# Second product with 512 moving columns, its low parts added by GpSimd, three early adj rows, edge steps placed anew

### What does this kernel compute?

```python
# x: (2048, 512) f32, adj: (2048, 2048) f32 of 0 and 1, with ones on the diagonal
# layer 1: attention over the few pairs (sub, obj) that are edges of adj; every row's default factor comes from adj
scores[:, sub, obj] = (q[sub] * k[obj]).sum(-1) / sqrt(64)
scores = where(adj == 0, -inf, scores); scores[:, i, i] = 1e-7
x1 = layernorm(x + (softmax(scores, axis=2).sum(0) / 8) @ x)
# layer 2: M = (adj + adj.T) / 2 + I, deg = M.sum(1), dinv = deg ** -0.5
norm = dinv[:, None] * M * dinv[None, :]
y = adj @ norm                       # the second product: own rows of adj times M
out = layernorm(x1 + y @ x1)         # the third product
```

### What does the change do?

- A matmul of the second product takes the high and the low own rows of one block together: 512 moving columns in place of twice 256. High and low sums then lie beside each other in one PSUM bank and are no longer added by the accumulation.
- ScalarE writes the high part of the result from the first half of the bank as before (`high_y`) and then also the scaled second half (`y_of_low`, f32). VectorE writes what the high part left over (`rest_y`, f32). GpSimd adds the two into the low part (`low_y`).
- `EARLY` is 3 in place of 4.
- The edge steps stand at other places of the second product; `select_y(0, 14)`, `score_rows` and `slot_degrees` come after its last block.
- VectorE's `own_low` is made in four steps with `attended(0)` and `attended(1)` between them; the order of `low_v`, `low_w`, `high_v` and `high_w` is changed.

```diff
         rows_in = [place(at * K, [P, N], f32) for at in (128, 136, 144, 152, 176)]
+        y_rest = place(16 * K, [P, 8, OWN], f32)
+        y_of_low = place(24 * K, [P, 8, OWN], f32)
         yT = place(160 * K, [P, NB, 2, OWN], f16)
...
         s_y, s_yhi, s_ylo = sem("own_rows_times_M"), sem("y_hi"), sem("y_lo")
+        s_yrest, s_yoflow = sem("y_beyond_hi"), sem("y_of_low_own_rows")
         s_mm3, s_stats3 = sem("result_product"), sem("moments3")
...
         TURNS = [(b, h) for b in range(TURNED) for h in range(2)]
-        EARLY, LAST = 4, 2
+        EARLY, LAST = 3, 2
         SYM_ORDER = [(b, 0) for b in LOADED[:EARLY]] + TURNS + [(b, 1) for b in LOADED[:EARLY]]
...
         KEPT_BY_DVE, HIGH_BY_DVE = 8, 2
-        SUM_BANK, SLOT_BANK, PREFIX_BANK, CORR_BANK, SELECT_BANK, OUT_BANKS = 5, 5, 4, 7, 6, (0, 1, 2)
+        SUM_BANK, SLOT_BANK, PREFIX_BANK, CORR_BANK, SELECT_BANK, OUT_BANKS = 5, 5, 4, 6, 7, (0, 1, 2)
 
...
                 sp.dma_start(w_in[:, k], w.rearrange("(k p) d -> p k d", p=P)).then_inc(s_w, 16)
-            sp.wait_ge(s_sum, 8)
-            for k, b in enumerate((bk, bq)):
-                sp.dma_start(bias[:, k], b.partition_broadcast(P)).then_inc(s_bias, 16)
             for b in range(NB):
...
                 sp.dma_start(acc_rows[b], acc[:, b]).then_inc(s_accst, 16)
+            for k, b in enumerate((bk, bq)):
+                sp.dma_start(bias[:, k], b.partition_broadcast(P)).then_inc(s_bias, 16)
             sp.wait_ge(s_norm3_act, 1)
...
 
+            def low_y(k):
+                pool.wait_ge(s_yrest, k + 1)
+                pool.wait_ge(s_yoflow, k + 1)
+                G.tensor_tensor(yT[:, k, 1], y_rest[:, k % 8], y_of_low[:, k % 8], ALU.add).then_inc(s_ylo, 1)
+
+            for k in range(11):
+                low_y(k)
             pool.wait_ge(s_slotidx, 1)
...
                                     bass.IndirectOffsetOnAxis(ap=subI, axis=0)).then_inc(s_accslot, 16)
+            for k in range(11, NB):
+                low_y(k)
+
             def general_path():
...
                 if first == 0:
-                    pe.wait_ge(s_top, 1)
+                    pe.wait_ge(s_edgelo, 2)
                     pe.wait_ge(s_atslot, 1)
...
                 elif first == 0:
-                    pe.wait_ge(s_ylo, k - 3)
+                    pe.wait_ge(s_yrest, k - 3)
+                    pe.wait_ge(s_yoflow, k - 3)
                 for j in range(first, end):
...
                         pe.wait_ge(s_symdiag, j + 1)
-                    for part in range(2):
-                        r = nc.tensor.matmul(ps[:, y_bank(k), 0:OWN], sym8[:, j, k * P:(k + 1) * P], own[:, j, part],
-                                             start=(j == part == 0), stop=(j == NB - 1 and part == 1 and k >= OB))
+                    r = nc.tensor.matmul(ps[:, y_bank(k), :], sym8[:, j, k * P:(k + 1) * P], own[:, j].rearrange("p a i -> p (a i)"),
+                                         start=j == 0, stop=(j == NB - 1 and k >= OB))
                 if end == NB and k < OB:
...
                 times_m(k, q * QUARTER, (q + 1) * QUARTER)
-                if (k, q) == (10, 1):
+                if (k, q) == (9, 3):
                     prefix()
...
                     fill()
-                elif (k, q) == (11, 3):
+                elif (k, q) == (11, 2):
                     pair_rows()
-                elif (k, q) == (13, 0):
+                elif (k, q) == (13, 2):
                     transpose_edges()
-                elif (k, q) == (13, 3):
+                elif (k, q) == (14, 2):
                     project()
-                elif (k, q) == (15, 1):
-                    score_rows()
-                    slot_degrees()
-                elif (k, q) == (15, 3):
-                    select_y(0, 14)
 
...
             pe.wait_ge(s_ylo, NB - 3)
-            product(0, range(0, 4), parts[0][1], 0)
+            select_y(0, 14)
+            score_rows()
+            slot_degrees()
+            product(0, range(0, 8), parts[0][1], 0)
             row_sums()
             select_y(14, NB)
-            product(0, range(4, 12), parts[0][1], 0)
+            product(0, range(8, 12), parts[0][1], 0)
             corrections()
...
                 A.activation(yT[:, k, 0], ps[:, y_bank(k), 0:OWN], ACT.Copy, scale=yscale[:, k:k + 1]).then_inc(s_yhi, 1)
+                if k >= 8:
+                    act.wait_ge(s_ylo, k - 7)
+                A.activation(y_of_low[:, k % 8], ps[:, y_bank(k), OWN:2 * OWN], ACT.Copy, scale=yscale[:, k:k + 1]).then_inc(s_yoflow, 1)
 
...
             high_y(4)
+            for b in range(4):
+                high_v(b)
+            high_y(5)
             high_w()
-            high_y(5)
-            for k in range(6, 13):
-                high_v(2 * k - 12)
-                high_v(2 * k - 11)
+            high_y(6)
+            high_v(4)
+            high_v(5)
+            high_y(7)
+            for k in range(8, 13):
+                high_v(2 * k - 10)
+                high_v(2 * k - 9)
                 high_y(k)
...
             edges_found = act.value_load(count[0:1, 0:1], min_val=0, max_val=E + OVER * EP)
+            high_y(13)
             high_edges()
-            high_v(14)
-            high_y(13)
-            high_v(15)
             for k in range(14, NB):
...
 
-            for b, half in SYM_ORDER[0:4]:
+            for b, half in SYM_ORDER[0:EARLY]:
                 add_symmetric(b, half)
...
                 keep(n)
-            for b, half in SYM_ORDER[4:14]:
+            for b, half in SYM_ORDER[EARLY:2 * EARLY + 6]:
                 add_symmetric(b, half)
...
             link(V.tensor_reduce(colsum, csum, AX.X, ALU.add))
-            for b, half in SYM_ORDER[14:]:
+            for b, half in SYM_ORDER[2 * EARLY + 6:]:
                 add_symmetric(b, half)
...
             link(V.scalar_tensor_tensor(dlo, dinv, OS, dhi, ALU.mult, ALU.subtract))
-            for b in range(0, NB, 4):
+            def own_low(g):
+                b = 4 * g
                 V.tensor_tensor(own[:, b:b + 4, 1], adjT8[:, b:b + 4, 0:OWN], deep(dlo[:, b:b + 4], OWN), ALU.mult).then_inc(s_ownlo, 1)
-            link(V.tensor_scalar(root_os, root[:, 0:OB], OS, None, ALU.mult))
-            for k in range(OB):
-                V.tensor_scalar(on_diag[:, k, 0], ident32, root_os[:, k:k + 1], None, ALU.mult).then_inc(s_ondiag, 1)
-                dve.wait_ge(s_ondiag, 2 * k + 1)
-                V.scalar_tensor_tensor(on_diag[:, k, 1], ident32, root_os[:, k:k + 1], on_diag[:, k, 0],
-                                       ALU.mult, ALU.subtract).then_inc(s_ondiag, 1)
+
+            def on_diagonal():
+                link(V.tensor_scalar(root_os, root[:, 0:OB], OS, None, ALU.mult))
+                for k in range(OB):
+                    V.tensor_scalar(on_diag[:, k, 0], ident32, root_os[:, k:k + 1], None, ALU.mult).then_inc(s_ondiag, 1)
+                    dve.wait_ge(s_ondiag, 2 * k + 1)
+                    V.scalar_tensor_tensor(on_diag[:, k, 1], ident32, root_os[:, k:k + 1], on_diag[:, k, 0],
+                                           ALU.mult, ALU.subtract).then_inc(s_ondiag, 1)
+
+            own_low(0)
+            own_low(1)
             V.tensor_copy(node16[:, :, 0], degm).then_inc(s_degm, 1)
...
 
-            def low_y(k):
+            def rest_y(k):
                 dve.wait_ge(s_yhi, k + 1)
-                V.scalar_tensor_tensor(yT[:, k, 1], ps[:, y_bank(k), 0:OWN], yscale[:, k:k + 1], yT[:, k, 0],
-                                       ALU.mult, ALU.subtract).then_inc(s_ylo, 1)
+                if k >= 8:
+                    dve.wait_ge(s_ylo, k - 7)
+                dve.wait_ge(s_yoflow, k + 1)
+                V.scalar_tensor_tensor(y_rest[:, k % 8], ps[:, y_bank(k), 0:OWN], yscale[:, k:k + 1], yT[:, k, 0],
+                                       ALU.mult, ALU.subtract).then_inc(s_yrest, 1)
 
...
 
+            own_low(2)
             attended(0)
+            own_low(3)
             attended(1)
+            on_diagonal()
             attended(2)
...
             y_scales(1)
-            low_y(0)
-            low_y(1)
+            rest_y(0)
+            rest_y(1)
             y_scales(2)
-            low_y(2)
-            low_y(3)
+            rest_y(2)
+            rest_y(3)
             y_scales(3)
-            low_y(4)
+            rest_y(4)
+            for b in range(0, 4):
+                low_v(b)
+            rest_y(5)
             low_w(0)
+            rest_y(6)
             low_w(1)
-            low_y(5)
-            low_v(0)
-            low_v(1)
-            low_y(6)
-            low_v(2)
-            low_v(3)
-            low_y(7)
+            rest_y(7)
             pick_valid()
-            low_y(8)
+            rest_y(8)
             low_v(4)
             low_v(5)
-            low_y(9)
+            rest_y(9)
             slot_hots()
+            rest_y(10)
             low_v(6)
-            low_v(7)
-            low_y(10)
             slot_indices()
-            low_v(8)
```

(20 more changed lines are left out.)

### What did one profiled run look like?

One profiled execution on the slowest core, in us unless ns is written; L12 is line 12 of the kernel. 1 busy time (PEld: TensorE's weight loads), 2 busy tenths in 40 slices (PEclk: granted clock), 3 DMA queues, 4 the chain that ended last, 5 costly groups with the idle time before them and its releaser, 6 DMA issues.

```text
span 235.3 us, 3671 instructions; the slowest of 8 cores (227.5 to 235.3 us)
## 1 busy us (share of the span) xinstructions
PE 216.6 (92%) x1353; PEld 130.5 (55%) x1353; DVE 138.3 (59%) x370; ACT 101.5 (43%) x202; POOL 113.2 (48%) x101
## 2 busy tenths in 40 slices
PE   8799799999959999999996999995988699999992
PEld 6344344444425544444442888884777558744771
DVE  1522123132495598398599999239999936618713
ACT  3255466570056556611112959999235410210003
POOL 5688888888843888888888843000005000000000
PEclk9999999999988999999999999999799799999997
DMA  5999999999999999999998669990003100000002
GB/s 148 290 237 268 272 288 266 326 301 324 317 310 293 310 310 343 335 320 314 314 303 265 195 201 267 371 321 9 0 4 88 47 3 0 0 3 0 4 4 95
DMA packets 18507, 47.45 MB, mean 202 GB/s; under 512 B 4213, under 2 KB 4850, under 8 KB 16818
## 3 DMA queue, kind: packets, MB, share of 16 engines
q1 hardware_dynamic: 15264, 46.01, 61.5%
q0 software_dynamic: 2800, 0.92, 3.9%
q10 hardware_dynamic: 418, 0.21, 0.3%
HBM read 42.33 MB, written 4.72 MB: 200 GB/s over the span
## 4 chain that ended last, share of the span: by engine, by line
POOL 45%; issue 28%; PE 19%; DMA 4%; DVE 2%; POOLq 0%; ACT 0%; ACTq 0%
POOL arena L366 45%; PE ps L604 9%; PE ps L530 4%; PE ps L473 2%; DMA arena<-x,arena 2%; DMA arena<-shift 2%; PE ps L509 2%; PE ps L480 1%; PE ps L463 1%; PE ps L612 0%; DVE arena L984 0%; DVE arena L986 0%; ACT arena L840 0%; PE ps L611 0%; ACTq L710 0%
## 5 line engine op out<-in xcount | busy, mean ns | idle before, releaser
L366 POOL DMA_INDIRECT arena<-adj,arena x80 | 106.7, 1333 | 35.6 <-issue 33.6
L419 PE MATMUL ps<-arena 128*128 128x512 f16 x496 | 110.2, 382 | 4.2 <-ACT arena L699 4.2
L419 PEld LDWEIGHTS ps<-arena 128*128 128x128 fp8e4 x496 | 48.2, 98 | 63.1 <-ACT arena L699 6.2
L530 PE MATMUL ps<-arena 128*128 128x256 f16 x512 | 60.5, 281 | 4.2 <-DVE arena L1134 2.4
L530 PEld LDWEIGHTS ps<-arena 128*128 128x128 fp8e4 x512 | 51.3, 101 | 12.3 <-DVE arena L1134 2.7
L699 ACT ACTIVATE arena<-arena 128x1024 fp8e4<-128x1024 f32 x30 | 31.7, 1057 | 40.0 <-DMA arena<-adjT 39.5
L1067 DVE SCALAR_TENSOR_TENSOR arena<-arena 128x1024 fp8e4<-128x1024 f32 x26 | 30.9, 1224 | 16.8 <-DMA arena<-adj 13.9
L873 DVE SCALAR_TENSOR_TENSOR arena<-arena 128x512 f16<-128x512 f32 x16 | 11.1, 692 | 31.8 <-ACT arena L708 31.8
L604 PE MATMUL ps<-arena 128*128 128x256 f16 (+1 forms) x144 | 21.5, 308 | 0.0
L743 ACT ACTIVATE arena<-ps,arena 128x256 f16<-128x256 f32 x16 | 7.2, 469 | 27.4 <-PE ps L530 27.4
L604 PEld LDWEIGHTS ps<-arena 128*128 128x128 f16 x144 | 14.0, 98 | 7.1
(11 more groups left out here) (207 smaller groups left out, 145.6 us busy)
## 6 DMA issues: line engine op xcount, KB each, us to landing
arena<-adjT SPq DMA_DIRECT2D x30, 512.0 KB, 14.0
arena<-adj SPq DMA_DIRECT2D x13, 1024.0 KB, 16.7
arena<-x SPq DMA_DIRECT2D x16, 256.0 KB, 9.0
arena<-x SPq DMA_DIRECT2D x4, 1024.0 KB, 15.3
acc_tab<-arena SPq DMA_DIRECT2D x16, 256.0 KB, 6.7
arena<-adj,arena POOLq DMA_INDIRECT x80, 6.8
arena<-adjT SPq DMA_DIRECT2D x4, 256.0 KB, 6.9
arena<-wkT SPq DMA_DIRECT2D x1, 1024.0 KB, 7.4
```

Source lines behind the costliest of these rows:

```text
L366: pool.indirect_dma_start(valid[:, c:c + 1], None, adj_flat, bass.IndirectOffsetOnAxis(ap=idx[:, c:c + 1], axis=0)).then_inc(s_valid, 16)
L419: r = nc.tensor.matmul(ps[:, n % 4 if n >= 8 else n, :], adjT8[:, j, n * P:(n + 1) * P], xhl[:, j, part], start=(j == part == 0), stop=(j ...
L530: r = nc.tensor.matmul(ps[:, y_bank(k), 0:OWN], sym8[:, j, k * P:(k + 1) * P], own[:, j, part], start=(j == part == 0), stop=(j == NB - 1 ...
```

### How long did it take before?

| | before |
|---|---|
| time, median of 3 runs | 234.95 us (234.05 to 236.54) |
| the profiled execution's own time | 237.18 us |
| its span (core 7, the slowest) | 235.3 us |
| spans of the 8 cores | 227.5 to 235.3 us |
| busy: TensorE / VectorE / ScalarE / GpSimd | 216.6 / 138.3 / 101.5 / 113.2 us |
| first matmul of the second product starts | 129.42 us |
| last matmul of the second product starts | 204.0 us |

### What was expected?

TensorE was taken to bound the kernel where the change acts, by columns, not matmul count. Terms: + 1 (junction) - 2 (wait for VectorE) - 1.3 (edge rows) = -2.3 us from 234.95, so 232.7 us, range 229.0 to 237.3.

### What happened to the run time?

The edit cost 1.6% of the run time.

| | before | after |
|---|---|---|
| time, median | 234.67 us (4 runs) | 238.99 us (237.34 to 239.52, 4 runs) |
| ratio, 95% interval | | 1.0159 (1.008 to 1.0237) |
| profiled execution's own time / span of its slowest core | 237.18 / 235.3 us | 237.34 / 235.5 us |
| start of the second product, mean of 8 cores | 128.7 us | 126.1 us |
| from there to the last matmul of the third product, mean of 8 cores | 97.9 us | 101.1 us |

What follows compares the result with a forecast made beforehand.

Steps and rivals of the forecast that it cites:

- Fusing the parts saves nothing on TensorE: Second product: TensorE is bound by columns, not matmul count, and the weight loads removed were already hidden; saves about nothing.
- Three early rows remove the wait for the casts at 65 to 75 us: At 65 to 75 us: 4 us goes, but TensorE waits ahead of the second product; net loss 0 to 1.7 us.
- The wait for VectorE within the second product: Wait for VectorE's low part, about 2.5 us plus 1.7 us clock dip: half of that wait left, gain about 2 us.
- The wait for the gathered edge rows: Wait of 2.5 us for gathered edge rows: transposes two quarter blocks (1.7 us) later win 1 to 1.7 us.
- The tail keeps its work and its slack: Tail: TensorE work kept, select and scores move inside it, and the edge chain keeps some us of slack.
- The way to slower: From the eighth block on, ScalarE's 7.5 us more work and longer chain stall TensorE: about 238.5 us; over 1% slower 0.20.

### Why was the prediction wrong?

The main cause of the measured outcome, 238.99 us against 234.67: the fused second product gives ScalarE a second pass and GpSimd an add for each block, and both delay VectorE, on which TensorE waits in this stage. With the second product alone taken back the kernel took 0.990 of the time before; putting only GpSimd's adds into that one gave 1.005, putting only ScalarE's second pass in gave 1.000, and the change as a whole 1.016. So the fused product costs 6 us, against 2.4 us that the rest of the change gains. Each part alone costs some us (3.5 for the adds, 2.4 for the pass, each give or take about 2.3 us), and which costs more is not shown.

The prediction was 232.7 us, in the range 229.0 to 237.3, with a chance of 0.20 for slower. Point by point:

- *Fusing the parts saves nothing on TensorE, since its time goes by columns.* Right. At full clock 10 us hold 48 matmuls of 512 columns or 95 of 256, about the same number of columns. The weight loads fell from 130.5 to 105.0 us busy and nothing came of it.
- *Three early rows remove the wait for the casts at 65 to 75 us (about 4 us with the clock), and TensorE waits as long ahead of the second product; net loss 0 to 1.7 us.* Right in kind. The wait went (1.4 to 6.9 us on the eight cores before), and 1.6 to 6.2 us of waiting stood ahead of the second product, with the granted clock at 0.60 to 0.68 in the 5 us behind it on six of the eight cores. That dip cost little: on the two cores without it TensorE reached its next wait for VectorE earlier and waited longer, 7.2 and 7.4 us beside 4.6 to 5.8, and the wait ended at the same time after the start. With four early rows in the changed kernel the ratio was 1.019 beside 1.016: no difference that the runs resolve.
- *The wait for VectorE within the second product (2.5 us and 1.7 us of clock) halves, gain about 2 us.* This is the step that failed. The waits at the banks (0 to 2.4 us a core) went, but the waiting came back at one place, the counting of the valid edges (`prefix`), as 4.6 to 7.4 us, 5.9 in the mean of 8 cores where it had been 0.4, with 6.7 to 8.1 us for the 24 matmuls behind it that take 5.3 at full clock. The step saw ScalarE full (9.97 of 10 us) and its second pass of 469 ns, but weighed it only as half of a wait won back. The second passes stand ahead of the high parts of the weights, which VectorE needs before it picks the edges: with the second product taken back these were done 2.2 us earlier, and with the second pass alone put back into that kernel 1.9 us later again, and the prefix by the same 1.9 us. And the step put GpSimd's adds at nothing. VectorE's instructions on SBUF stretch beside them: from the high parts of the weights to the prefix the changed kernel takes 1.1 us more than with the second product taken back. The clock behind the wait costs 1.2 us more. Together that is about the 4.4 us by which the stage is longer than with the second product taken back.
- *The wait for the gathered edge rows falls by 1 to 1.7 us through the later place of the transposes.* Right: it was 1.0 to 2.5 us a core, mean 1.4, and is 0, as is the 1.3 us at `fill`. With the old places in the changed kernel the ratio rose to 1.030, so the places are worth about 3 us together, more than was forecast for this one.
- *The tail keeps its work and its slack.* Right: the one wait left there is 0.4 us.
- *The way to slower: ScalarE falls behind and the longer chain keeps TensorE waiting at each block, 238.5 us.* Its time is near the 238.99 us measured, and ScalarE does fall behind, but the wait is one, at the prefix, and not one at each block. It does lie in the amount of work: with the picking of the edges moved ahead in VectorE's order, the wait at the prefix fell to 0 to 1.7 us on the four cores read, and 5.0 to 7.5 us of waits in all stayed, most of them at the next banks and edge steps.

Open: the split of the 4.4 us rests on one profiled execution of each kernel. With the adds alone put back the prefix came 2.7 us later and not 1.1, since on four cores GpSimd made its adds in a row beside the low parts of the weights; what the adds cost thus hangs on what they meet. Fused matmuls whose low part is written without GpSimd were not tried.

### What carries over to other kernels?

Wider matmuls gained nothing here, since 10 busy us held as many columns in narrow ones: read that first. Work moved off the bottleneck engine has to be priced on the engine that the bottleneck waits for, and a helper engine's operation by what it does to its neighbour's instructions, not by its own idle time. Where one wait follows another, taking the first away moves it; look at the sum of the waits of the stage.

### What did the runs show of the hardware?

- GpSimd's adds (two f32 inputs of 128x256 on SBUF) stretch VectorE's instructions with two SBUF inputs. The group of 16 low parts of x1, 128x512, took 742 to 746 ns each without adds and 862 to 1040 with them (means of the eight cores of the changed kernel); the 125x80 scan 0.33 and 0.77 to 0.84 us. VectorE's `rest_y`, with one input in PSUM, stayed at 479 ns. The adds themselves took 0.71 to 0.75 us, or about 1.16 beside VectorE, and one or two on each core 2.0 to 2.9. On core 2 of the changed kernel even a 128x4 instruction, 0.17 us elsewhere, took 1.59 us within a row of five adds:

```profile
153.20 3.47 POOL L374 TENSOR_TENSOR arena<-arena 128x256 f16<-128x256 f32 x5
...
153.74 1.59 DVE L1177 SCALAR_TENSOR_TENSOR arena<-arena 128x4 f32<-128x4 f32 x1
```

  The Trainium skill, page "SBUF — State Buffer", section "Who interferes with whom", says that a VectorE instruction with two SBUF inputs and a GpSimd instruction that reads SBUF exclude each other, while one with at most one SBUF input, outside the two-port modes, does not contend. These traces agree in both cases. The 1.59 us is longer than one add of 0.7 us, so there VectorE was held for more than one of them. In the kernel with only the adds put back, a 128x512 instruction of VectorE took 5.17 us (0.68 elsewhere) beside a row of six adds.
- A matmul of 512 columns came every 215.7 ns at full clock ((5.34 - 0.38) / 23), two of 256 every 218 ns (2 x (5.40 - 0.27) / 47). Fusing 256 pairs is thus worth some 0.7 us by these rows. The Trainium skill, page "TensorE: Matmul & The Clock Gate", section "Wait — 56ns, not 53.3ns?", puts a fixed 2.5 ns on each matmul at the full clock; the difference of 2.6 ns here agrees.
- TensorE's granted clock after a wait: in the kernel with the second product taken back, 48 matmuls of 256 columns behind the prefix took 5.40 us, at a granted clock of 1.00 (2.4 GHz), on three cores that had waited 1.0 to 2.0 us and on one that had waited 3.4; on the four others, with waits of 3.4 to 3.8 us, they took 7.1 to 8.1 us, at 0.66 to 0.76 in the mean, part of them at 1.2 GHz. In the changed kernel, with waits of 4.6 to 7.4 us, all eight cores show it, at 0.66 to 0.80. So there a wait of 5.9 us cost TensorE about 8 in the mean (5.9 + 7.5 - 5.3).
